# A four-layer graph network on one core: edge scores from the diagonal rightwards, the rest turned from them, and every order laid out anew

## The chip, the core and the metric

One core of one Trainium2 chip runs one launch of the kernel. The metric is the device time of that launch in microseconds (us). Before the change three runs took 2997.23, 3000.3 and 3004.21 us: a median of 3000.3.

## What is computed

32 graphs of 512 nodes with 256 features pass through four layers, each `x = x + layer(relu(layernorm(x)), adj)`. Cut to what matters here:

```python
# layers 0 and 3: graph attention with one head (scores f_i + f_j, leaky relu, mask, softmax, times Wh)
# layer 1: multi-head attention with 8 heads of 32, masked by adj
# layer 2: scores by type of edge
def edge_score(a):
    s = jnp.einsum('bid,bjd->bij', hidden * a, hidden)   # s[i, j] == s[j, i]
    return jax.nn.leaky_relu(s, LEAKY_SLOPE)
alpha = jnp.where(adj == 1, edge_score(a0), NEG_INF)     # types 2 to 4 do not occur in this adj
out = softmax(alpha) @ hidden
```

The sum over features of `hidden[i] * a * hidden[j]` is symmetric in i and j. The adjacency holds zeros and ones, so the branches for the types 2 to 4 are not taken.

## The kernel before, in words

Everything of a graph lies on chip. The 512 nodes are four tiles of 128 partitions; a full 512 by 512 matrix is four banks of PSUM, one a tile of rows. The work is cut into some 280 named steps a graph, and each engine has a list of steps written out by hand (PE_ORDER, DVE_ORDER, ACT_ORDER, POOL_ORDER, SP_ORDER) that it goes through once a pass. A step carries a stage, and in pass n it works on graph n minus stage, so several graphs are in flight: while one is in layers 2 and 3, the next is in layer 1 and the one after it in layer 0. The middle passes are a hardware loop; the six before it and the five behind it are written out with the stages that are live. Engines meet by semaphores alone, one for each family of steps (class Done). BANK_TABLE says which of the eight PSUM banks each TensorE step fills, and a step waits until the bank's former content has been read (`await_empty`).

TensorE (PE) does the products (`products`, L1191) and turns tiles by products with the identity (`turn`, L1185); the mixes of layer 1 stand at L1279. VectorE (DVE) and ScalarE (ACT) empty the banks. An f32 product shows twice in the trace, one record for each of its two passes through the array, and a turned block of 128 by 128 shows once.

The steps around the change, in the order in which a pass meets them on PE before:

- `output` (layer 1 ends), then `gather 0 0`, `0 1`, `0 3` (layer 0 of the next graph: attention times Wh), 4 products of 257 columns each.
- `turn 2 1` and `turn 2 0`: the normalised nodes of layer 2 (hs, written by ACT's `relu 2`, L779) are turned, 8 blocks. ACT copies them to hT (`turn_copy`, L790) and scales them by a0 into `ha` (`edge_scale`, L765).
- `gather 0 2`, the last tile of layer 0, and `census`, one turned block that counts edge types.
- `edge 2, 0, 3, 1`: per tile of rows two products of 512 columns, ha by hT, 8 in all. DVE takes each bank into `edge` where the mask says so (`edge_take`, L924).
- `turn 1 0`, `turn 1 1`: the normalised nodes of layer 1 of the next graph, and then `qk`, four times two products of 512 columns.

`relu 1`, on which `turn 1` waits, stands at the end of a chain through all engines that begins with the four `gather 0` banks: DVE inverts the row sums (`elu_scale`, L990), ACT makes the two parts of the elu from each bank (`elu_parts`, L819 and L820), DVE merges them for two tiles at once (`elu_merge`, L996) and adds x (`elu_add`, L1005), takes mean and variance (`stats`, `moments`, L944 to L952), GpSimd (POOL) makes the inverse deviation (`rstd`, L718), and ACT normalises (`relu`, L779).

Of the kernel before, what the change touches and what calls it, by code (L numbers as in the profile page):

```python
# [37 lines left out]
PE_ORDER = [  # L38
    (2, "census"), (2, "edge", 2), (2, "edge", 0), (2, "edge", 3), (2, "edge", 1), (2, "edge_rest"), (1, "turn", 1, 0),
    (1, "turn", 1, 1), (1, "qk", 0), (1, "qk", 1), (1, "qk", 3), (1, "qk", 2), (2, "edge_turn", 2), (2, "edge_turn", 3),  # L40
    (2, "edge_turn", 0), (2, "edge_turn", 1), (1, "v", 1), (2, "edge_gather", 3), (2, "edge_gather", 2),
    (1, "scores", 0, 3, 0), (1, "scores", 0, 0, 1), (1, "scores", 0, 0, 0), (2, "edge_gather", 1), (1, "scores", 0, 1, 1),
    (2, "edge_gather", 0), (1, "scores", 0, 2, 1), (1, "probs_turn", 0, 0, 1), (1, "probs_turn", 0, 0, 0),
    (1, "scores", 0, 2, 0), (1, "probs_turn", 0, 1, 1), (1, "probs_turn", 0, 3, 0), (1, "v", 0),
    (1, "probs_turn", 0, 2, 0), (0, "turn", 0, 0), (1, "scores", 0, 1, 0), (0, "turn", 0, 1), (1, "scores", 0, 3, 2),
    (1, "scores", 0, 0, 2), (2, "turn", 3, 0), (1, "scores", 0, 1, 2), (1, "scores", 0, 2, 2), (2, "turn", 3, 1),
    (0, "project", 0, 0), (2, "project", 3, 0), (2, "project", 3, 2), (2, "project", 3, 1), (2, "project", 3, 3),
    (1, "scores", 0, 3, 1), (1, "probs_turn", 0, 1, 0), (2, "target", 3), (2, "peak", 3), (1, "scores", 0, 1, 3),
    (1, "scores", 0, 3, 3), (1, "probs_turn", 0, 2, 1), (1, "scores", 0, 0, 3), (0, "project", 0, 2),
    (1, "probs_turn", 0, 1, 2), (1, "probs_turn", 0, 3, 1), (1, "scores", 1, 1, 0), (1, "probs_turn", 0, 3, 2),  # L50
    (1, "scores", 0, 2, 3), (1, "mix", 0, 0), (1, "mix", 0, 1), (1, "probs_turn", 0, 0, 2), (1, "probs_turn", 0, 2, 2),
    (1, "scores", 1, 0, 0), (0, "project", 0, 1), (0, "project", 0, 3), (1, "probs_turn", 0, 1, 3),
    (1, "probs_turn", 0, 0, 3), (1, "probs_turn", 0, 3, 3), (1, "scores", 1, 0, 3), (1, "scores", 1, 3, 0),
    (0, "target", 0), (1, "mix", 0, 2), (1, "probs_turn", 0, 2, 3), (1, "scores", 1, 0, 1), (1, "scores", 1, 2, 0),
    (0, "peak", 0), (1, "probs_turn", 1, 0, 0), (2, "gather", 3, 2), (1, "scores", 1, 2, 1), (2, "gather", 3, 0),
    (1, "probs_turn", 1, 1, 0), (1, "scores", 1, 1, 1), (1, "scores", 1, 3, 1), (1, "mix", 0, 3),
    (1, "probs_turn", 1, 2, 0), (1, "probs_turn", 1, 0, 1), (1, "probs_turn", 1, 2, 1), (1, "probs_turn", 1, 3, 0),
    (1, "scores", 1, 2, 2), (1, "spread", 0), (1, "scores", 1, 1, 2), (1, "probs_turn", 1, 1, 1), (2, "gather", 3, 3),
    (1, "scores", 1, 1, 3), (1, "scores", 1, 0, 2), (1, "probs_turn", 1, 3, 1), (1, "scores", 1, 3, 3),
    (1, "scores", 1, 3, 2), (1, "mix", 1, 0), (1, "scores", 1, 2, 3), (1, "probs_turn", 1, 0, 2),  # L60
# [1288 lines left out]
```

## Time and profile before

| | before |
|---|---|
| median of three runs | 3000.3 us |
| profiled execution: its own time, its span | 3001.66 us, 2999.9 us |
| busy: PE, DVE, ACT, POOL | 2829.9 us (94%), 2343.8 (78%), 2271.9 (76%), 349.1 (12%) |
| PE idle ahead of turned hs, released by ACT's relu (L779) | 65.5 us, 66 times |
| PE idle ahead of `qk`, released by ACT's copies to hT (L790) | 26.5 us, 34 times |
| PE idle ahead of `edge`, released by ACT's ha (L765) | 13.0 us, 32 times |

The profile is of one execution. An engine's row gives its busy time; ends of matmuls are modelled and overlap the next one's start, so that the step from one start to the next is the better measure of what a matmul costs. A waiting engine's row names what released it.

### The profile page before, as it was taken

How to read it: one execution, taken by the hardware profiler on the slowest of the kernel's cores; microseconds unless marked ns; L12 is line 12 of the kernel's file. 1: busy time of each engine (PE TensorE's matmuls, PEld its weight loads, DVE VectorE, ACT ScalarE, POOL GpSimd, SP SyncE). 2: the span in 40 equal slices, each digit the busy share in tenths (PEclk: the TensorE clock that was granted, in tenths of full speed). 3: DMA queues.
4: the chain of work that ended last, by engine and by line, in shares of the span. 5: the costliest groups of instructions: out<-in, count | busy, mean ns of one | idle time of the engine just before them, and what ended most of it. 6: DMA issues, size and time to landing. Idle time of an engine off the chain costs nothing. (4 is left out here: it accounts for less than half of the span.)

```text
span 2999.9 us, 65689 instructions
## 1 busy us (share of the span) xinstructions
PE 2829.9 (94%) x21620; PEld 2160.5 (72%) x21620; DVE 2343.8 (78%) x6234; ACT 2271.9 (76%) x5250; POOL 349.1 (12%) x362
## 2 busy tenths in 40 slices
PE   5899999999999999999999999999999999999985
PEld 3677777777777777777777777777777787777764
DVE  3687788888778888778888778888778888778873
ACT  2788777888777888777888777888777888777872
POOL 1011110111110111110111110111110111110100
PEclk8999999999999999999999999999999999999997
DMA  2223221222221222221222221222221222221210
GB/s 74 71 72 85 72 85 40 68 77 84 70 84 38 66 77 84 70 84 38 66 77 84 70 84 38 66 77 84 70 84 39 66 77 84 70 84 41 58 64 8
DMA packets 223949, 204.74 MB, mean 68 GB/s; under 512 B 82304, under 2 KB 199296, under 8 KB 223872
## 3 DMA queue, kind: packets, MB, share of 16 engines
q1 hardware_dynamic: 221664, 201.66, 22.7%
q10 hardware_dynamic: 2208, 2.10, 0.2%
q8 instruction: 43, 0.70, 0.1%
q14 instruction: 34, 0.28, 0.0%
HBM read 103.03 MB, written 50.33 MB: 51 GB/s over the span
## 5 line engine op out<-in xcount | busy, mean ns | idle before, releaser
L831 ACT ACTIVATE row_scores<-row_scores,rowmin 128x512 f32<-128x512 f32 x1024 | 736.6, 729 | 34.0 <-DVE rowmin L1041 33.6
L1041 DVE CUSTOM_DVE_ANT_0 row_scores<-bank,mask 128x512 f32<-128x512 f32 x1024 | 674.6, 686 | 58.5 <-PE bank L1191 19.3
L1185 PE MATMUL bank<-ident,row_scores 128*128 128x128 f32 x4096 | 552.2, 275 | 4.8 <-DVE z_hi L968 2.8
L1185 PEld LDWEIGHTS bank<-ident,row_scores 128*128 128x128 f32 x4096 | 470.3, 141 | 89.2 <-issue 30.6
L840 ACT COPY attend_probs<-bank 128x512 f32<-128x512 f32 x768 | 420.0, 588 | 8.3 <-PE bank L1185 4.5
L718 POOL TENSOR_TENSOR rstd<-veps,minus_half 128x4 f32<-128x4 f32 x128 | 130.2, 1017 | 2518.3 <-DVE veps L952 2518.3
L1191 PE MATMUL bank<-ks,qs 96*128 96x512 f16 x1024 | 340.7, 382 | 7.1 <-DMA ks<-head_parts 4.0
L779 ACT ACTIVATE hs<-xs,norm_bias,rstd 128x256 f32<-128x256 f32 x384 | 199.0, 591 | 178.3 <-POOL norm_bias L721 178.3
L1279 PE MATMUL bank<-attend_probs,values 128*32 128x128 f32 x8192 | 268.2, 276 | 0.0
L1191 PE MATMUL bank<-wh,back_probs 128*128 128x257 f32 x1024 | 251.1, 389 | 9.9 <-DVE back_probs L984 9.9
L1191 PE MATMUL bank<-w_scored,hT 128*128 128x258 f32 x1024 | 251.5, 389 | 2.8 <-ACT hT L790 1.3
L1279 PEld LDWEIGHTS bank<-attend_probs,values 128*32 128x32 f32 x8192 | 210.5, 110 | 60.2 <-issue 40.6
L1191 PE MATMUL bank<-wh,front_probs 128*128 128x257 f32 x1024 | 234.9, 383 | 9.6 <-DVE front_probs L984 9.6
L1191 PE MATMUL bank<-hT,ha 128*128 128x512 f32 x512 | 231.2, 605 | 13.0 <-ACT ha L765 13.0
L1191 PE MATMUL bank<-hs,back_probs 128*128 128x256 f32 x1024 | 238.7, 381 | 0.8 <-DVE back_probs L1138 0.8
L1191 PEld LDWEIGHTS bank<-w_scored,hT 128*128 128x128 f32 x1024 | 192.2, 193 | 42.0 <-DVE rowmin L1041 10.1
L1191 PEld LDWEIGHTS bank<-wh,back_probs 128*128 128x128 f32 x1024 | 188.8, 192 | 46.0 <-DVE back_probs L984 10.3
L1191 PEld LDWEIGHTS bank<-hs,back_probs 128*128 128x128 f32 x1024 | 195.8, 191 | 34.3 <-DVE back_probs L1138 1.1
L1191 PEld LDWEIGHTS bank<-wh,front_probs 128*128 128x128 f32 x1024 | 193.7, 192 | 36.3 <-DVE front_probs L984 9.8
L1185 PE MATMUL bank<-ident,hs 128*128 128x128 f32 x1024 | 150.6, 281 | 66.0 <-ACT hs L779 65.5
L831 ACT ACTIVATION_READ_ACCUMULATOR row_scores<-row_scores,rowmin 128x1 f32 x1024 | 207.8, 203 | 0.0
L1185 PEld LDWEIGHTS bank<-ident,hs 128*128 128x128 f32 x1024 | 117.7, 143 | 123.9 <-ACT hs L779 69.2
(105 smaller groups left out, 4544.6 us busy)
## 6 DMA issues: line engine op xcount, KB each, us to landing
adj_in<-in_adj SPq DMA_DIRECT2D x32, 1024.0 KB, 6.8
qs<-head_parts SPq DMA_DIRECT2D x192, 128.0 KB, 3.0
ks<-head_parts SPq DMA_DIRECT2D x192, 128.0 KB, 2.8
x_new<-in_x SPq DMA_DIRECT2D x32, 512.0 KB, 3.8
head_parts<-hi SPq DMA_DIRECT2D x64, 256.0 KB, 2.1
head_parts<-lo SPq DMA_DIRECT2D x64, 256.0 KB, 2.4
adjc<-adjc SPq DMA_DIRECT2D x32, 512.0 KB, 7.4
adjT<-adjT SPq DMA_DIRECT2D x32, 512.0 KB, 2.8
```

What stands on the lines that cost most here:

```text
L718: nc.gpsimd.tensor_tensor(rstd[:, l], veps[:, l], minus_half[:, :], ALU.pow).then_inc(pool_chain, 1)
L779: last = nc.scalar.activation(hs[i][:, t], x[:, t], ACT.Relu, bias=norm_bias[:, l, t:t + 1], scale=rstd[:, l, t:t + 1])
L831: nc.scalar.activation(row_scores[:, slot], row_scores[:, slot], ACT.Exp, scale=-1.0, bias=rowmin[:, gr, n:n + 1], accum_out=row_den[:, gr ...
L840: nc.scalar.copy(attend_probs[:, (gr * NT + t) % P_SLOTS, hh], banks[bank_of["probs_turn", gr, hh, t]][:, :]).then_inc(probs_copied[gr].se ...
L1041: nc.vector.tensor_tensor_reduce(out=row_scores[:, slot_of(gr, hh, t)], in0=banks[bank_of["scores", gr, hh, t]][:, :], in1=mask[0][:, t], ...
L1185: last = nc.tensor.transpose(bank[:, t * P:(t + 1) * P], src(t), ident[:, :])
L1191: last = nc.tensor.matmul(bank[:, a * width:(a + 1) * width], lhsT, rhs, start=(n == 0), stop=(n == len(sums) - 1))
L1279: last = nc.tensor.matmul(bank[hh * HD:(hh + 1) * HD, t * P:(t + 1) * P], values[:, q, e:e + HD], attend_probs[:, (gr * NT + t) % P_SLOTS, ...
```

## The change

- `edge t` makes only the columns from its own tile rightwards: 512, 384, 256 and 128 columns for the tiles 0 to 3, where all four had 512.
- New on DVE: `edge_keep t` for the tiles 0, 1, 2 copies what lies right of the diagonal block from the bank into `raw_edge` in SBUF (384, 256 and 128 columns).
- New on PE: `edge_mirror t` for the tiles 1, 2, 3 turns the blocks that are missing on the left from `raw_edge` into the same bank, 6 blocks in all. It waits for the keeps of all tiles up to its own by their count; as tile 0 is kept last, `edge_mirror 1` waits for all three.
- `edge_take t` waits for `edge_mirror t` (tile 0 for `edge 0`).
- `ha` has one half in place of two, `over` is gone: `count_over_one` writes its unused result into the mask of layer 2 and waits until that is free, and `edge_mask` waits for it.
- All five orders and the bank table are new. The loop starts at another step; the sequence that follows is in the main the same, with steps changed about.

```diff
+        raw_edge = [sb(f"raw_edge{t}", [P, N - (t + 1) * P], F32) for t in range(NT - 1)]
...
                     if name == "edge_mask":
                         edge_taken.wait(dve, graph - 1)
                         adjc_copied.wait(dve, graph)
+                        counted.wait(dve, graph)
                         type_mask(0).then_inc(edge_masked.sem, 1)
+                    if name == "edge_keep":
+                        t, = args
+                        edge_filled.wait(dve, graph, ("edge", t))
+                        nc.vector.tensor_copy(raw_edge[t][:, :], banks[bank_of["edge", t]][:, (t + 1) * P:]
+                                              ).then_inc(edge_kept.sem, 1)
                     if name == "edge_take":
                         t, = args
-                        filled = edge_filled.count(dve, graph, ("edge", t))
+                        made, whole = (edge_mirrored, ("edge_mirror", t)) if t else (edge_filled, ("edge", t))
+                        filled = made.count(dve, graph, whole)
...
                         if edge_filled.first(step):
                             edge_scaled.wait(pe, graph)
-                        product(now, step, N, edge_terms(0, t)).then_inc(edge_filled.sem, 1)
+                        bank = await_empty(pe, now, step)
+                        for k in range(DC):
+                            last = nc.tensor.matmul(bank[:, t * P:], ha[:, k, t * P:(t + 1) * P], hT[1][:, k, t * P:],
+                                                    start=(k == 0), stop=(k == DC - 1))
+                        last.then_inc(edge_filled.sem, 1)
+                    if name == "edge_mirror":
+                        t, = args
+                        edge_kept.wait(pe, graph, *(("edge_keep", r) for r in range(min(t + 1, NT - 1))))
+                        for r in range(t):
+                            last = nc.tensor.transpose(banks[bank_of["edge", t]][:, r * P:(r + 1) * P],
+                                                       raw_edge[r][:, (t - r - 1) * P:(t - r) * P], ident[:, :])
+                        last.then_inc(edge_mirrored.sem, 1)
```

How the orders move, at three places of a pass. A row is a source line, an operation, what it writes and reads (buffer numbers left out), the size written and how many follow each other; line numbers of the changed kernel are larger by up to 15.

First, PE from the layer-1 output to `qk` (`ha` by hT are the edge scores, `front_probs` the gathers of layer 0, `over_one` the census; the branch for more edge types, which is not taken, is left out). Before:

```order
L1191 MATMUL bank<-woT,heads 128x256 x8
L1191 MATMUL bank<-wh,front_probs 128x257 x12
L1185 MATMUL bank<-ident,hs 128x128 x8
L1191 MATMUL bank<-wh,front_probs 128x257 x4
L1236 MATMUL bank<-ident,over_one 128x128
L1191 MATMUL bank<-hT,ha 128x512 x8
L548 TENSOR_LOAD more_types
...
L1185 MATMUL bank<-ident,hs 128x128 x8
L1191 MATMUL bank<-hT,wqT 128x512 x2
```

And of the change:

```order
L1206 MATMUL bank<-woT,heads 128x256 x8
L1206 MATMUL bank<-wh,front_probs 128x257 x12
L1200 MATMUL bank<-ident,hs 128x128 x8
L1251 MATMUL bank<-ident,over_one 128x128
L1206 MATMUL bank<-wh,front_probs 128x257 x4
L1313 MATMUL bank<-hT,ha 128x256 x2
L1313 MATMUL bank<-hT,ha 128x384 x2
L1313 MATMUL bank<-hT,ha 128x512 x2
L1321 MATMUL bank<-ident,raw_edge 128x128 x3
L1313 MATMUL bank<-hT,ha 128x128 x2
L1321 MATMUL bank<-ident,raw_edge 128x128 x3
...
L1200 MATMUL bank<-ident,hs 128x128 x8
```

The census goes ahead of the last gather, the tiles 2, 1 and 0 are made before the first mirror, and nothing else has moved between the two turns of hs.

Second, ACT over the same stretch (`hs` first is `relu 2`, the pair elu_pos and elu_exp is one `elu_parts`, `ha` is `edge_scale`, the last `hs` is `relu 1`). Before:

```order
L819 ACTIVATE elu_pos<-bank,rcp 128x256
L820 ACTIVATE elu_exp<-bank,rcp 128x256
L779 ACTIVATE hs<-xs,norm_bias,rstd 128x256 x4
L819 ACTIVATE elu_pos<-bank,rcp 128x256
L820 ACTIVATE elu_exp<-bank,rcp 128x256
L790 COPY hT<-bank 128x512 x2
L765 ACTIVATE ha<-hT,edge_a 128x512 x2
L819 ACTIVATE elu_pos<-bank,rcp 128x256
L820 ACTIVATE elu_exp<-bank,rcp 128x256
L819 ACTIVATE elu_pos<-bank,rcp 128x256
L820 ACTIVATE elu_exp<-bank,rcp 128x256
...
L779 ACTIVATE hs<-xs,norm_bias,rstd 128x256 x4
```

And of the change:

```order
L823 ACTIVATE elu_pos<-bank,rcp 128x256
L824 ACTIVATE elu_exp<-bank,rcp 128x256
L783 ACTIVATE hs<-xs,norm_bias,rstd 128x256 x4
L823 ACTIVATE elu_pos<-bank,rcp 128x256
L824 ACTIVATE elu_exp<-bank,rcp 128x256
...
L794 COPY hT<-bank 128x512 x2
L823 ACTIVATE elu_pos<-bank,rcp 128x256
L824 ACTIVATE elu_exp<-bank,rcp 128x256
L769 ACTIVATE ha<-hT,edge_a 128x512 x2
L823 ACTIVATE elu_pos<-bank,rcp 128x256
L824 ACTIVATE elu_exp<-bank,rcp 128x256
```

`edge_scale` changes places with the third `elu_parts`; the fourth, of the tile gathered last, stays behind both.

Third, PE around the mixes of layer 1 (L1279 before, L1294 of the change; 16 instructions are one `mix` of a tile, 32 are two in a row). Before, one of the two places with two in a row:

```order
L1191 MATMUL bank<-ks,qs 128x512
L1279 MATMUL bank<-attend_probs,values 32x128 x32
L1185 MATMUL bank<-ident,row_scores 128x128 x8
```

And of the change, the same mixes:

```order
L1206 MATMUL bank<-w_scored,hT 128x258 x2
L1294 MATMUL bank<-attend_probs,values 32x128 x16
L1206 MATMUL bank<-ks,qs 128x512
...
L1206 MATMUL bank<-ks,qs 128x512 x2
L1294 MATMUL bank<-attend_probs,values 32x128 x16
L1206 MATMUL bank<-ks,qs 128x512
L1294 MATMUL bank<-attend_probs,values 32x128 x16
```

The eight mixes of a graph stood in six groups and stand in eight now; the last pair of layer 1 is parted in the same way, by the turn of the row sums (`spread 1`).

## Rows read from the trace of the kernel before

**Rows 1.** One pass by stretches: us, busy PE PEld DVE ACT POOL, PEclk, DMA share, GB/s

```profile
1400.68:1490.62 89.94, 87.29 (x676) 66.87 (x676) 72.93 (x196) 70.86 (x165) 10.87 (x11) 1.00 0.24 70
```

**Rows 2.** Census, line L1236: duration ns min/median/max, first and last start us

```profile
L1236 PE MATMUL bank<-ident,over_one x32: 271/271/445, 142.0 to 2928.0; 128*128 128x128 f32 x32
```

**Rows 3.** PE in order of time between two passes: start us, us, instructions, [idle before]

```profile
1487.30 1.09 PE L1185 MATMUL bank<-ident,hs 128*128 128x128 f32 x8 [0.67 <-ACT hs L779]
1488.23 1.90 PE L1191 MATMUL bank<-wh,front_probs 128*128 128x257 f32 x8
...
1490.62 7.13 PE L1191 MATMUL bank<-hT,ha 128*128 128x512 f32 x16 [0.38 <-ACT ha L765]
1498.54 1.09 PE L1185 MATMUL bank<-ident,hs 128*128 128x128 f32 x8 [0.80 <-ACT hs L779]
1500.43 1.98 PE L1191 MATMUL bank<-hT,wqT 128*128 128x512 f32 x4 [0.80 <-ACT hT L790]
```

**Rows 4.** ACT in order of time, the same stretch

```profile
1488.05 1.07 ACT L790 COPY hT<-bank 128x512 f32<-128x512 f32 x2
1489.15 1.33 ACT L765 ACTIVATE ha<-hT,edge_a 128x512 f32<-128x512 f32 x2
1490.39 0.45 ACT L819 ACTIVATE elu_pos<-bank,rcp 128x256 f32<-128x256 f32 x1
...
1491.11 0.47 ACT L819 ACTIVATE elu_pos<-bank,rcp 128x256 f32<-128x256 f32 x1
```

**Rows 5.** DVE in order of time, the same stretch

```profile
1491.97 0.69 DVE L996 SCALAR_TENSOR_TENSOR elu_exp<-elu_exp,elu_pos 128x512 f32<-128x512 f32 x1 [0.80 <-ACT elu_exp L820]
...
1494.77 0.16 DVE L952 TENSOR_SCALAR veps<-mv 128x4 f32<-128x4 f32 x1
```

**Rows 6.** PE in order of time: turned blocks, and products of 256 columns

```profile
1507.40 1.91 PE L1185 MATMUL bank<-ident,edge 128*128 128x128 f32 x16
...
1510.87 3.62 PE L1191 MATMUL bank<-hs,back_probs 128*128 128x256 f32 x16
```

**Rows 7.** PE in order of time around three groups of mixes (L1279)

```profile
1445.59 1.95 PE L1279 MATMUL bank<-attend_probs,values 128*32 128x128 f32 x64
1447.47 1.09 PE L1185 MATMUL bank<-ident,row_scores 128*128 128x128 f32 x8
...
1466.12 0.60 PE L1191 MATMUL bank<-ks,qs 96*128 96x512 f16 x2
1466.56 0.60 PE L1185 MATMUL bank<-ident,row_scores 128*128 128x128 f32 x4
1466.99 0.60 PE L1191 MATMUL bank<-ks,qs 96*128 96x512 f16 x2
1467.52 1.08 PE L1279 MATMUL bank<-attend_probs,values 128*32 128x128 f32 x32
1468.53 0.39 PE L1191 MATMUL bank<-ks,qs 96*128 96x512 f16 x1
...
1473.95 2.09 PE L1279 MATMUL bank<-attend_probs,values 128*32 128x128 f32 x64
1475.96 2.00 PE L1191 MATMUL bank<-wh,back_probs 128*128 128x257 f32 x8
```

**Rows 8.** PE in order of time: projections to Wh in a long and a short row

```profile
1435.92 4.79 PE L1191 MATMUL bank<-w_scored,hT 128*128 128x258 f32 x20
...
1448.62 1.91 PE L1191 MATMUL bank<-w_scored,hT 128*128 128x258 f32 x8
```

**Rows 9.** The last pass, PE in order of time: edge scores of the last graph

```profile
2930.14 10.19 PE L1191 MATMUL bank<-hT,ha 128*128 128x512 f32 x16 [1.68 <-ACT ha L765]
```

**Rows 10.** PE in the second graph's pass, after an idle stretch

```profile
110.16 1.09 PE L1185 MATMUL bank<-ident,row_scores 128*128 128x128 f32 x4 [2.08 <-DVE z_hi L968]
```

**Rows 11.** Two stretches of 4 us, columns as in rows 1

```profile
108.00:112.00 4.00, 1.92 (x7) 1.00 (x6) 3.36 (x12) 4.00 (x12) 0.00 (x0) 0.76 0.00 0
1497.00:1501.00 4.00, 2.40 (x12) 1.19 (x11) 3.18 (x6) 2.48 (x5) 2.37 (x1) 1.00 0.00 0
```

More of the change, by code:

```diff
@@ L38 @@
 PE_ORDER = [
[L39 to L58, printed above, removed]
@@ L64 @@
-    (0, "gather", 0, 0), (0, "gather", 0, 1), (0, "gather", 0, 3), (1, "turn", 2, 1), (1, "turn", 2, 0),
-    (0, "gather", 0, 2),
+    (2, "scores", 1, 1, 2), (2, "scores", 1, 1, 3), (2, "scores", 1, 3, 2), (2, "probs_turn", 1, 1, 1),
+    (2, "scores", 1, 0, 2), (2, "probs_turn", 1, 2, 0), (3, "gather", 3, 3), (2, "scores", 1, 0, 3),
+    (2, "scores", 1, 2, 2), (2, "probs_turn", 1, 3, 1), (2, "probs_turn", 1, 2, 1), (2, "mix", 1, 0),
+    (2, "scores", 1, 2, 3), (2, "probs_turn", 1, 0, 2), (2, "probs_turn", 1, 1, 2), (2, "scores", 1, 3, 3),
@@ new lines @@
+    (2, "mix", 1, 1), (2, "probs_turn", 1, 3, 2), (2, "probs_turn", 1, 0, 3), (2, "probs_turn", 1, 2, 2),
+    (2, "spread", 0), (2, "probs_turn", 1, 3, 3), (2, "probs_turn", 1, 2, 3), (2, "probs_turn", 1, 1, 3),
+    (2, "mix", 1, 2), (2, "spread", 1), (2, "mix", 1, 3), (3, "gather", 3, 1), (2, "output", 0), (2, "output", 1),
+    (1, "gather", 0, 1), (1, "gather", 0, 3), (1, "gather", 0, 0), (2, "turn", 2, 0), (2, "turn", 2, 1), (2, "census"),
+    (1, "gather", 0, 2), (2, "edge", 2), (2, "edge", 1), (2, "edge", 0), (2, "edge_mirror", 1), (2, "edge_mirror", 2),
@@ L153 @@
-    "target": {(3,): 0, (0,): 1},
-    "peak": {(3,): 4, (0,): 2},
-    "mix": {(0, 0): 3, (1, 0): 6},
-    "gather": {(3, 2): 7, (3, 0): 5, (3, 3): 6, (3, 1): 2, (0, 0): 1, (0, 1): 0, (0, 3): 6, (0, 2): 2},
-    "spread": {(0,): 5, (1,): 1},
-    "output": {(1,): 1, (0,): 6},
+    "scores": {(1, 1, 2): 3, (1, 1, 3): 5, (1, 3, 2): 7, (1, 0, 2): 6, (1, 0, 3): 7, (1, 2, 2): 3, (1, 2, 3): 5,
[4 rows of a table added]
+    "probs_turn": {(1, 1, 1): 4, (1, 2, 0): 0, (1, 3, 1): 4, (1, 2, 1): 6, (1, 0, 2): 3, (1, 1, 2): 7, (1, 3, 2): 4,
[4 rows of a table added]
@@ new lines @@
+    "gather": {(3, 3): 2, (3, 1): 6, (0, 1): 2, (0, 3): 5, (0, 0): 0, (0, 2): 1, (3, 2): 2, (3, 0): 4},
+    "mix": {(1, 0): 2, (0, 0): 1},
+    "spread": {(0,): 5, (1,): 4},
+    "output": {(0,): 0, (1,): 7},
+    "turn": {(2, 0): 6, (2, 1): 4, (1, 0): 4, (1, 1): 0, (0, 1): 6, (3, 1): 7, (3, 0): 5, (0, 0): 0},
+    "census": {(): 6},
+    "edge": {(2,): 3, (1,): 0, (0,): 7, (3,): 6},
+    "qk": {(1,): 0, (0,): 1, (2,): 3, (3,): 4},
+    "edge_turn": {(1,): 1, (0,): 6, (2,): 7, (3,): 0},
+    "v": {(1,): 2, (0,): 7},
```

173 lines of the change are left out of this document (93 added, 80 removed), and 16 rows, old and new, of the table BANK_TABLE.

## The prediction, made before the changed kernel had run

> **What bounds the kernel now.** I first read the stretches of one pass: TensorE is busy 87.29 of 89.94 us, VectorE 72.93, ScalarE 70.86 [rows 1]. The census, once a graph, starts 32 times between 142.0 and 2928.0 us [rows 2], so 31 passes take (2928.0 - 142.0) / 31 = 89.87 us each, 2786 us together; the filling before and the draining behind are the rest. Then I read TensorE in order of time between two passes [rows 3]. The reader should see four waits there, 0.67, 0.38, 0.80 and 0.80 us, together 2.65 us, which is 89.94 less 87.29: all of TensorE's idle time in a pass lies around the edge scores, and in the remaining 77 us it never stops. So a pass has two parts with different limits. From `qk` to the outputs, TensorE's own work sets the time. From the outputs to `turn 1`, it waits for chains through the other engines. What matters for the change is which of the two the edge scores lie in.
>
> They lie in the second. The edge products start at 1490.62 and last 7.13 us, then TensorE waits 0.80 us for the `hs` of layer 1 before it can turn them at 1498.54 [rows 3]. That `hs` does not depend on the edge scores. Its chain comes from the gathers of layer 0: ScalarE makes the last elu parts from 1491.11 on, behind `edge_scale` and another tile's parts [rows 4], VectorE merges them at 1491.97 and has mean and variance at 1494.77 [rows 5], and GpSimd and ScalarE take the rest up to 1498.54.
>
> **The edge products.** 16 records of 512 columns take 7.13 us, 0.45 each [rows 3]; 16 of 256 columns take 3.62, 0.23 each [rows 6]; 384 columns I put between them, at 0.34. Tiles 2, 1 and 0 have four records each: 4 x (0.23 + 0.34 + 0.45) = 4.1 us. Tile 3 has four of 128 columns, which the trace does not show as a product: at least a turned block, 1.91 / 16 = 0.12 [rows 6], at most a product of 256, 0.23, hence 0.5 to 0.9 us. The six mirrored blocks are turned blocks, 6 x 0.12 = 0.7. The sum is 5.3 to 5.7 us against 7.13: TensorE works 1.4 to 1.8 us less in a pass, 42 to 54 us in 30 passes.
>
> **Why I count that as nothing.** Walk the stretch from `turn 2` at 1487.30, which the change reaches in the same way, the outputs, three gathers and `relu 2` standing as before. ScalarE's copies start at 1488.05, the second 0.48 later; the elu parts that now follow start at 1489.01 and take the 0.72 us between 1490.39 and 1491.11; `edge_scale` runs from 1489.73, its two starts 1.24 us together (1489.15 to 1490.39), and the last elu parts start at 1490.97, not 1491.11 [rows 4]. The chain to `turn 1` is therefore 0.14 us shorter, and it ends at 1498.40. TensorE gets `ha` 1.47 us after 1489.73 (1490.62 less 1489.15), at 1491.2, and ends the tiles 2, 1, 0 at 1495.3. Then it must wait for VectorE to keep tile 0: 384 columns, below the 0.69 us of a 512-column instruction [rows 5], say 0.5, with 0.2 us of handing over on either side, so 1496.1 to 1496.2. The keeps of the tiles 1 and 2 hide in this: VectorE ends the variance at 1494.9 and is free. Mirrors, tile 3 and the last mirrors take 1.2 to 1.6 us, to 1497.4 or 1497.8. TensorE then stands before `turn 1` 0.6 to 1.0 us early. The 1.4 to 1.8 us that it saved have become waits: for `ha` (0.6 more), for the keep (0.9), and again for `hs`. What I book is the chain alone, -0.14 us a pass. If the cover were gone, that is, if the chain ended earlier than TensorE does, the margin of 0.6 to 1.0 us is what could still come through.
>
> The later takes (tile 3 ends about 0.3 us later than the last take did) are followed by the row maxima without the statistics that stood between, which gives the time back before the edge probabilities are turned. `edge_mask`'s new wait is for a ScalarE instruction that ends some 5 us ahead of it; the dropped second half of `ha` and `over` free memory, not time.
>
> **The other stretch.** From `qk` to the outputs TensorE never stops, so there each gap adds. Parting mixes costs something: two in a row take 1447.47 - 1445.59 = 1.88 us, one alone 1468.53 - 1467.52 = 1.01, so parting the first pair adds 0.14; the second pair takes 2.01 (1473.95 to 1475.96) and parting adds 0.01. Every group also has a gap ahead: the same two score products take 0.53 us to the next start ahead of a mix (1466.99) and 0.44 ahead of turned blocks (1466.12), so 0.09 a group [rows 7]. Two more groups: 0.15 + 0.18 = +0.33 us a pass.
>
> The same work in another order also meets ScalarE and VectorE at other places. Before, one such place is visible: 20 records of projection take 4.79 us where 8 take 1.91, that is 0.24 us of short waits inside a row without a marked idle time [rows 8]. In the new order I followed the steps of layer 1 by these durations and found four places where TensorE comes 0.1 to 0.3 us early: `turn 3 1` (after `relu 3`), `project 3 2` (after the copies of the turned blocks, only four steps behind them), `probs_turn 0 2 3` and `scores 1 0 2` (its bank). Together 0.3 to 0.9 us where 0.24 stood. A walk of 77 us is not good to 0.3 us, so I take +0.2 with ends at -0.3 and +0.9.
>
> **The sum.** -0.14 + 0.33 + 0.2 = +0.39 us a pass, in 30 passes +11.7 us. In the last pass nothing else runs, and there the edge products are on the path: 10.19 us for 16 records [rows 9]; ten sixteenths of the columns are 6.4, and 0.9 for the keep and 1.2 to 1.8 for tile 3's share of handing over and mirrors come back, so -1 to -2, taken as -1. Together +10.7. The profiled execution took 3001.66 us, 1.4 above the median of 3000.3: 3012.4 by the profile, 3011 against the median. With the ends (-0.14 + 0.33 - 0.3 = -0.1; -0.14 + 0.33 + 0.9 = +1.1) the forecast covers 2995 to 3033. Some 0.2% of the time, 6 us, is what three runs can tell from no change.
>
> **The rivals.**
>
> *The saved work comes through.* If the chain behind `relu 1` ended 0.6 to 1.0 us earlier than I place it, TensorE's shorter work would set `turn 1`. For it: the margin is there, and the last gather itself ends about 1 us before ScalarE turns to its parts. Against it: ScalarE takes its list in order, and both `edge_scale` and the other parts stand ahead. It decides from `turn 1` following `turn 2` by less than 11.1 us (11.24 before [rows 3]). Price: 30 x (0.14 + 0.6 to 1.0) = 22 to 34 us with the mixes paid at +10, so 2975 to 2988; if all 1.8 us came, 2955.
>
> *The short waits go.* If the new order meets none of the four places and loses the 0.24 us too, a pass gives -0.14 + 0.33 - 0.24 = -0.05: about 2998, no change.
>
> *The clock falls.* Behind an idle stretch of 2.08 us [rows 10] the granted clock of a 4 us stretch was 0.76 [rows 11], so its lower level, 1.2 GHz, stood there for 4 x 0.24 x 2 = 1.9 us; with two idle times of 0.80 us between 1497 and 1501 it stayed at 1.00 [rows 11]. The change has three waits of 0.6 to 1.1 us between 1490 and 1500, with short work between. Each fall costs half the time at the lower level, 1 to 2 us: in every third pass +15, 3026; in every pass 3040 to 3070. [...] The steady passes before bear idle times of this size at full clock, so I give it little.
>
> **How the numbers follow.** The forecast's mechanism gets 0.77: with its spread, 0.03 of that lies below 2994.3, 0.28 within 6 us of 3000.3, 0.46 above. The saved work coming through gets 0.12, all faster. The waits that go get 0.04, no change. The clock gets 0.07, slower. Faster 0.15, the same 0.32, slower 0.53. The range 2984 to 3034 leaves out most of the saved work (0.09), and the high ends of the clock and of the waits (0.09).
>
> **What would show it.** Right: `turn 1` again waits for `hs` 0.6 us or more; a wait of 0.6 to 1.0 us between the edge products of tile 0 and the first mirror, and one of about 1 us for `ha`; 11.1 us from `turn 2` to `turn 1`; TensorE busy some 1.2 us less in a pass, the pass no shorter. Eight groups of mixes with a gap each. Wrong: no wait at `turn 1`, a pass under 89.6 us, a clock under 1.00 in the middle passes, or one wait over 1 us between `qk` and the outputs.

## The result and the profile after

The changed kernel takes 3034.8 us (median of 4 runs, 3031.1 to 3037.6) where the kernel before takes 3001.6 (median of 4): 1.0111 times as long, with a 95% interval of 1.0094 to 1.0129. It is 33 us slower. Slower had the highest chance, but the forecast was 11 us (3011), and the time lies 0.8 us above the range.

The first view is the census of the changed kernel, once a graph, against [rows 2]: duration in ns (min/median/max), first and last start in us.

```profile
L1251 PE MATMUL bank<-ident,over_one x32: 294/294/448, 140.9 to 2961.1; 128*128 128x128 f32 x32
```

The profiled span grew from 2999.9 to 3029.3 us. The first census comes 1.1 us earlier, what follows the last one is 3.7 us shorter (68.2 instead of 71.9), and the 31 passes between take 90.97 us on average instead of 89.87: 34 us more. All of the loss is in the passes, but they are not alike. 23 of 31 take 90.3 to 90.4 us, and the last one 89.9. Seven take 1.7 to 5.9 us more, together 20 us. The next view is the changed kernel by stretches: an undisturbed pass, a long one, and 12 us around `turn 1` in either; columns as in rows 1.

```profile
1059.40:1149.73 90.33, 85.90 (x681) 66.95 (x681) 73.96 (x198) 70.38 (x165) 11.29 (x11) 1.00 0.22 70
1511.07:1604.31 93.24, 88.86 (x682) 68.44 (x682) 73.98 (x198) 70.54 (x165) 11.29 (x11) 0.96 0.20 67
1154.00:1166.00 12.00, 9.52 (x36) 5.17 (x37) 9.95 (x19) 7.80 (x17) 0.84 (x2) 1.00 0.17 60
1515.00:1527.00 12.00, 9.44 (x28) 5.23 (x28) 8.69 (x18) 5.41 (x12) 1.17 (x2) 0.72 0.11 39
```

Against [rows 1], TensorE's busy time in an undisturbed pass fell by 1.39 us (87.29 to 85.90), and from census to census the pass grew by 0.40 (89.93 to 90.33). In the long pass the granted clock is 0.96, and in the 12 us around its `turn 1` it is 0.72: for over half of them TensorE had its lower level, 1.2 GHz. Before, no stretch between 113.5 and 2922.7 us was below full clock. Now each of the seven long passes has one, in six of them right behind `turn 1`.

TensorE in order of time in the undisturbed pass, the stretch of [rows 3] with the first output product ahead of it (start us, us, instructions, [idle before]):

```profile
1135.97 3.62 PE L1206 MATMUL bank<-woT,heads 128*128 128x256 f32 x16
...
1145.96 1.09 PE L1200 MATMUL bank<-ident,hs 128*128 128x128 f32 x8 [1.17 <-ACT hs L783]
1147.38 0.29 PE L1251 MATMUL bank<-ident,over_one 128*128 128x128 f32 x1 [0.33 <-ACT hT L794]
1147.51 1.90 PE L1206 MATMUL bank<-wh,front_probs 128*128 128x257 f32 x8
1149.73 4.14 PE L1313 MATMUL bank<-hT,ha 128*128 128x256 f32 x12 [0.33 <-ACT ha L769]
1154.60 0.55 PE L1321 MATMUL bank<-ident,raw_edge 128*128 128x128 f32 x3 [0.72 <-DVE raw_edge L1100]
1154.98 0.61 PE L1313 MATMUL bank<-hT,ha 128*128 128x128 f32 x4
1155.43 0.49 PE L1321 MATMUL bank<-ident,raw_edge 128*128 128x128 f32 x3
1157.08 1.09 PE L1200 MATMUL bank<-ident,hs 128*128 128x128 f32 x8 [1.16 <-ACT hs L783]
1158.90 1.98 PE L1206 MATMUL bank<-hT,wkT 128*128 128x512 f32 x4 [0.73 <-ACT hT L794]
```

Before, the first output product stood here:

```profile
1477.80 3.62 PE L1191 MATMUL bank<-woT,heads 128*128 128x256 f32 x16
```

From `turn 2` to `turn 1` it is 11.12 us (11.24 before), with the work shorter and the waits longer: for the kept block 0.72, for `hs` of layer 1 1.16. But `turn 2` itself now waits 1.17 us for its `hs`, not 0.67. From the first output product to `turn 2` it is 9.99 us where it was 9.50, and that alone is more than the pass's 0.40. GpSimd and VectorE, in order of time just ahead of it, show why:

```profile
1141.94 1.44 POOL L722 TENSOR_TENSOR rstd<-veps,minus_half 128x4 f32<-128x4 f32 x1 [52.09 <-DVE veps L960]
...
1153.63 1.01 POOL L722 TENSOR_TENSOR rstd<-veps,minus_half 128x4 f32<-128x4 f32 x1 [9.97 <-DVE veps L960]
```

```profile
1141.70 0.16 DVE L960 TENSOR_SCALAR veps<-mv 128x4 f32<-128x4 f32 x1
...
1141.85 0.67 DVE L928 TENSOR_SCALAR mask<-adjc 128x2048 int16<-128x2048 bf16 x1
```

Before:

```profile
1483.78 1.02 POOL L718 TENSOR_TENSOR rstd<-veps,minus_half 128x4 f32<-128x4 f32 x1 [48.05 <-DVE veps L952]
```

```profile
1488.68 0.67 DVE L920 TENSOR_SCALAR mask<-adjc 128x2048 int16<-128x2048 bf16 x1
```

The same `rstd` takes 1.01 us for layer 1 and 1.44 for layer 2. Beside the longer one runs VectorE's `edge_mask`, which the new order puts close behind the moments of layer 2. Before, it stood long after that `rstd`.

One of the seven long passes has a cause of its own. VectorE in order of time in the pass that begins at 321.6:

```profile
381.52 0.48 DVE L1173 SCALAR_TENSOR_TENSOR result<-bank,rcp,xs 128x256 f32<-128x256 f32 x1
385.34 0.69 DVE L1059 COPY attend_probs<-bank 128x512 f32<-128x512 f32 x1 [3.34 <-issue]
```

VectorE stands still for 3.34 us and waits for nothing that the profile shows. TensorE waits 3.04 us for it, and the clock falls there. This comes once, in the filling passes, which have code of their own.

### The profile page after: what moved, and what is told of

Same layout as the page of the kernel before. It is cut to its first block, busy times and chain, and to the rows that moved or that the text cites. A ratio compares the mean times of both kernels' runs of the same rounds, so it can differ in the third digit from the quotient of the medians.

```text
span 3029.3 us, 66718 instructions
## 1 busy us (share of the span) xinstructions
PE 2797.9 (92%) x21812; PEld 2166.6 (72%) x21812; DVE 2376.5 (78%) x6330; ACT 2258.7 (75%) x5250; POOL 362.1 (12%) x362
## 4 chain that ended last, share of the span: by engine, by line
PE 76%; ACT 9%; DVE 6%; POOL 3%; issue 2%; ACTq 0%; DMA 0%; POOLq 0%; SPq 0%; DVEq 0%
PE bank L1206 44%; PE bank L1200 22%; PE bank L1294 8%; ACT hs L783 4%; POOL rstd L722 3%; ACT hT L794 2%; DVE stats L952 2%; ACT ha L769 1%; DVE mv L957 1%; ACT elu_exp L824 1%; DVE xs L1082 1%; DVE elu_exp L1004 1%; DVE xs L1013 1%; POOL norm_bias L725 0%; ACT elu_pos L823 0%
## 5 line engine op out<-in xcount | busy, mean ns | idle before, releaser
L1200 PE MATMUL bank<-ident,row_scores 128*128 128x128 f32 x4096 | 572.3, 275 | 4.6 <-ACT row_scores L835 3.8
L1200 PEld LDWEIGHTS bank<-ident,row_scores 128*128 128x128 f32 x4096 | 478.2, 141 | 91.9 <-issue 20.8
L844 ACT COPY attend_probs<-bank 128x512 f32<-128x512 f32 x768 | 430.6, 595 | 13.8 <-PE bank L1200 9.2
L722 POOL TENSOR_TENSOR rstd<-veps,minus_half 128x4 f32<-128x4 f32 x128 | 143.3, 1120 | 2202.2 <-DVE veps L960 2202.2
L1294 PE MATMUL bank<-attend_probs,values 128*32 128x128 f32 x8192 | 277.6, 276 | 3.1 <-DVE attend_probs L1059 3.0
L1294 PEld LDWEIGHTS bank<-attend_probs,values 128*32 128x32 f32 x8192 | 209.4, 110 | 67.0 <-issue 35.1
L1206 PE MATMUL bank<-hs,back_probs 128*128 128x256 f32 x1024 | 231.4, 379 | 0.8 <-ACT back_probs L882 0.8
L835 ACT ACTIVATION_READ_ACCUMULATOR row_scores<-row_scores,rowmin 128x1 f32 x1024 | 217.1, 212 | 0.0
L1059 DVE COPY attend_probs<-bank 128x512 f32<-128x512 f32 x256 | 176.1, 688 | 40.2 <-PE bank L1200 27.4
```

Of the source, the lines that this page charges most:

```text
L722: nc.gpsimd.tensor_tensor(rstd[:, l], veps[:, l], minus_half[:, :], ALU.pow).then_inc(pool_chain, 1)
L835: nc.scalar.activation(row_scores[:, slot], row_scores[:, slot], ACT.Exp, scale=-1.0, bias=rowmin[:, gr, n:n + 1], accum_out=row_den[:, gr ...
L844: nc.scalar.copy(attend_probs[:, (gr * NT + t) % P_SLOTS, hh], banks[bank_of["probs_turn", gr, hh, t]][:, :]).then_inc(probs_copied[gr].se ...
L1059: nc.vector.tensor_copy(attend_probs[:, (gr * NT + t) % P_SLOTS, hh], banks[bank_of["probs_turn", gr, hh, t]][:, :]).then_inc(probs_moved[ ...
L1200: last = nc.tensor.transpose(bank[:, t * P:(t + 1) * P], src(t), ident[:, :])
L1206: last = nc.tensor.matmul(bank[:, a * width:(a + 1) * width], lhsT, rhs, start=(n == 0), stop=(n == len(sums) - 1))
```

## The experiments

My theory after the comparison, A: the loss has three parts, `edge_mask` beside `rstd` (0.4 us a pass), half clock behind the waits around the edge scores (13 to 15 us), and a few us once in the filling passes. The rivals: B, the parted mixes and short waits make the 0.40, as predicted; C, the clock falls because of the longer wait ahead of `turn 2`, or because of the orders, or whatever TensorE does there.

### e1: edge_mask moved

```diff
-    (2, "elu_scale", 1), (3, "edge_mask"), (2, "elu_scale", 0), (2, "elu_scale", 3), (2, "masks"), (2, "elu_merge", 0),
-    (3, "count_types"), (2, "elu_add", 0), (2, "elu_scale", 2), (2, "stats", 1, 0), (2, "stats", 1, 1),
+    (2, "elu_scale", 1), (2, "elu_scale", 0), (2, "elu_scale", 3), (2, "masks"), (2, "elu_merge", 0), (3, "edge_mask"),
+    (3, "count_types"), (2, "elu_add", 0), (2, "elu_scale", 2), (2, "stats", 1, 0), (2, "stats", 1, 1),
```

> The changed kernel with one VectorE step moved: edge_mask stands behind elu_merge 0, no longer right behind the moments of layer 2. Theory A (VectorE's mask of 2048 16-bit elements runs beside GpSimd's rstd of layer 2 and slows it from 1.02 to 1.44 us): rstd 1.02 us again, TensorE's wait for hs before turn 2 falls from 1.17 to about 0.7, an undisturbed pass from 90.33 to 89.9, 30 x 0.45 = 13 us less: about 3021, with some 6 half-clock stretches left. Theory B (the +0.40 us a pass is the parted mixes and short waits between qk and the outputs, as predicted): no change, 3035. Theory C (the clock falls because of the longer wait ahead of turn 2): the falls go too, about 3003.

Measured: 3036.4 us, 1.0116 of before (1.0101 to 1.0130), the same as the changed kernel. GpSimd's `rstd` in the view by groups (busy us, mean ns, idle before), `turn 2` in order of time, then an undisturbed pass and 12 us around `turn 1` of another (columns as in rows 1):

```profile
L722 POOL TENSOR_TENSOR rstd<-veps,minus_half 128x4 f32<-128x4 f32 x128 | 129.8, 1014 | 2204.7 <-DVE veps L960 2204.7
```

```profile
1146.49 1.09 PE L1200 MATMUL bank<-ident,hs 128*128 128x128 f32 x8 [0.72 <-ACT hs L783]
```

```profile
1150.26:1240.15 89.89, 85.89 (x681) 66.97 (x681) 73.87 (x198) 70.38 (x165) 10.85 (x11) 1.00 0.21 70
1519.00:1531.00 12.00, 10.11 (x29) 4.75 (x28) 8.38 (x16) 7.18 (x16) 0.00 (x0) 0.86 0.05 19
```

`rstd` is back at 1.01 us (mean 1014 ns; 1120 in the changed kernel, where one of four is slowed), the wait ahead of `turn 2` at 0.72, the undisturbed pass at 89.90, so the first part of A holds and B falls. All 14 traces of this document bear it out: `rstd` takes 1.38 us or more in the 107 places of 1792 where `edge_mask` runs beside it, and at most 1.03 in all others. One of the 107 stands in the kernel before, in its last pass (1.38 us from 2922.20), where I could have read the price. But the time did not move, because half clock now stands behind `turn 1` in 16 passes instead of 6. In the profiled executions some 13 us are won by the pass and some 18 lost behind `turn 1`. That also speaks against C in its first form: the wait ahead of `turn 2` became shorter and the falls more.

### e2: TensorE kept busy in the waits

```diff
+            def fill(n):
+                for _ in range(n):
+                    nc.tensor.matmul(banks[5][:, :], ha[:, 0, 0:P], hT[1][:, 0], start=True, stop=True)
...
                         last.then_inc(edge_filled.sem, 1)
+                        if t == 0:
+                            fill(1)
...
                         last.then_inc(edge_mirrored.sem, 1)
+                        if t == NT - 1:
+                            fill(2)
```

> The changed kernel with three further products of 512 columns on TensorE in each pass, 1.3 us, whose result is read by nobody: one in the wait for the kept block, two in the wait ahead of turn 1. Theory A (about 14 to 20 of the 33 us are half-clock stretches that follow the waits around the mirrors): no half clock behind turn 1, steady passes still 90.3 us, 14 to 18 us faster than the changed kernel: 3016 to 3021, although it does more. Rival (the long passes have another cause, the clock falls whatever TensorE does there): 3035 or, where the filling is not covered, up to 30 x 1.3 = 39 us more, 3074.

Measured: 3027.2 us, 1.0094 (1.0079 to 1.0109). No stretch between 81 and 2948 us is below full clock. A filling product is two records, so that I had added 2.6 us a pass, not 1.3: 0.4 us of it found no cover, a pass takes 90.70 (90.33 in the changed kernel), and 30 x 0.4 = 12 us of the gain of about 20 went there. The clock follows what TensorE does in these waits; e7 repeats this with less filling.

### e3: full width in the new orders

The mirrors and kept blocks leave the orders, and each edge product has all columns again:

```diff
-                            last = nc.tensor.matmul(bank[:, t * P:], ha[:, k, t * P:(t + 1) * P], hT[1][:, k, t * P:],
+                            last = nc.tensor.matmul(bank[:, :], ha[:, k, t * P:(t + 1) * P], hT[1][:, k],
```

> The changed kernel with one part undone: all 16 edge products again over 512 columns, no kept blocks, no mirrors; the new orders and bank table stay. Theory A (the new orders cost 0.40 us a pass, the symmetric scores cost only through the clock): turn 1 still follows turn 2 by 11.1 us, no half clock in the steady passes, 3012 to 3018. Rival 1 (the saved TensorE work does come through): 1.4 us a pass more, 3077. Rival 2 (all is in the orders): 3035 with the same half-clock stretches.

Measured: 3027.9 us, 1.0094 (1.0079 to 1.0108). TensorE in order of time:

```profile
1146.58 1.09 PE L1196 MATMUL bank<-ident,hs 128*128 128x128 f32 x8 [1.16 <-ACT hs L779]
...
1150.36 7.13 PE L1309 MATMUL bank<-hT,ha 128*128 128x512 f32 x16 [0.33 <-ACT ha L765]
1157.69 1.09 PE L1196 MATMUL bank<-ident,hs 128*128 128x128 f32 x8 [0.21 <-ACT hs L779]
```

`turn 1` follows `turn 2` by 11.11 us with 7.13 us of edge products as with about 5.1 us of products and mirrors: what the symmetric scores save does not reach the pass (90.36, the changed kernel's 90.33). In the steady passes the clock never falls. The time is 10 us above what I expected, for the filling passes lose 12 us here, with waits of TensorE of 1.4 to 3.0 us that e4, in the old orders, does not show behind 131 us. No run takes these waits apart. So the new orders cost nearly as much without the symmetric scores as the whole change does (1.0111), without a fall of the clock in the steady passes.

### e4: the symmetric scores alone, in the orders of before

```diff
-    (2, "census"), (2, "edge", 2), (2, "edge", 0), (2, "edge", 3), (2, "edge", 1), (2, "edge_rest"), (1, "turn", 1, 0),
+    (2, "census"), (2, "edge", 2), (2, "edge", 1), (2, "edge", 0), (2, "edge_mirror", 1), (2, "edge_mirror", 2),
+    (2, "edge", 3), (2, "edge_mirror", 3), (2, "edge_rest"), (1, "turn", 1, 0),
```

> The other part alone: the kernel before with its orders and bank table, with the symmetric edge scores put in (products right of the diagonal, kept blocks, mirrors; four banks of the edge scores changed so that turn 1 meets none still in use). Theory A: turn 1 follows turn 2 by 11.2 us as before, an undisturbed pass is 89.9 us, and half-clock stretches appear behind the mirrors in some passes: 3003 to 3025. Rival 1 (saved work comes through): 2955 to 2970. Rival 2 (all of the loss is in the orders): 3001, full clock throughout.

Measured: 3029.3 us (3016.0 to 3031.5), 1.0090 (1.0076 to 1.0105). TensorE in order of time, and 12 us around `turn 1` in this pass and in the one before (columns as in rows 1):

```profile
1504.52 1.09 PE L1200 MATMUL bank<-ident,hs 128*128 128x128 f32 x8 [0.67 <-ACT hs L783]
...
1508.48 4.14 PE L1313 MATMUL bank<-hT,ha 128*128 128x256 f32 x12 [1.02 <-ACT elu_exp L824]
1513.27 0.55 PE L1321 MATMUL bank<-ident,raw_edge 128*128 128x128 f32 x3 [0.65 <-DVE raw_edge L1100]
...
1515.75 1.09 PE L1200 MATMUL bank<-ident,hs 128*128 128x128 f32 x8 [1.16 <-DVE edge L932]
```

```profile
1515.00:1527.00 12.00, 10.45 (x43) 6.27 (x44) 9.68 (x20) 6.85 (x16) 2.36 (x1) 1.00 0.14 47
1423.50:1435.50 12.00, 10.54 (x32) 5.30 (x33) 8.16 (x17) 5.79 (x14) 2.36 (x1) 0.86 0.12 44
```

An undisturbed pass is 89.90 us and `turn 1` follows `turn 2` by 11.2, as before: saved work, nothing saved. The row names VectorE's `edge_take` as what ended the wait, since it empties the bank that `turn 1` fills here; it ends 0.07 us behind `hs` (1515.69 and 1515.62), so that both set `turn 1`. In 20 passes the clock falls behind `turn 1`, for 1.7 us each: 33 us. So in the old orders the symmetric scores alone bring nearly the whole loss, and by the clock. The two parts do not add up: e3 and e4 cost 28 and 27 us by their ratios, both together 33; with the new orders the clock falls in 6 passes and not in 20.

### e7: both remedies at once

e1's order with e2's filling cut to what the waits cover: 256 columns ahead of the mirrors, 512 ahead of `turn 1`.

```diff
+                nc.tensor.matmul(banks[5][:, 0:n], ha[:, 0, 0:P], hT[1][:, 0, 0:n], start=True, stop=True)
...
+                            fill(N // 2)
...
+                            fill(N)
```

> The changed kernel with edge_mask behind elu_merge 0 and with two idle products that nobody reads, small enough to lie inside the waits: one of 256 columns ahead of the mirrors (0.44 us of a wait of 0.72), one of 512 ahead of turn 1 (0.87 of 1.16). Theory A (loss = mask beside rstd, 0.44 us a pass, plus half-clock stretches behind the edge scores, plus a few us once for code that arrives late in the first four passes): rstd 1.02, pass 89.9 us throughout, no half clock after the fourth pass, 2999 to 3007, the same as the kernel before although TensorE does 1.3 us more in a pass. Rival (parted mixes and short waits still cost 0.3 to 0.5 a pass): 3010 to 3015 with a pass of 90.3.

Measured: 3005.4 us, 1.0019 (1.0010 to 1.0027). TensorE in order of time and over 12 us:

```profile
1412.87 0.59 PE L1215 MATMUL bank<-hT,ha 128*128 128x256 f32 x2
1413.76 0.55 PE L1326 MATMUL bank<-ident,raw_edge 128*128 128x128 f32 x3 [0.29 <-DVE raw_edge L1100]
...
1414.92 1.02 PE L1215 MATMUL bank<-hT,ha 128*128 128x512 f32 x2
1416.24 1.09 PE L1200 MATMUL bank<-ident,hs 128*128 128x128 f32 x8 [0.30 <-ACT hs L783]
```

```profile
1416.00:1428.00 12.00, 11.03 (x46) 6.79 (x47) 8.74 (x17) 7.46 (x17) 0.93 (x1) 1.00 0.17 58
```

A steady pass is 89.9 us (the longest 90.02), and none has a fall of the clock. 1.3 us more work a pass that nobody reads, and 31 us less than e1, which differs in nothing else. The remaining 5 us above before lie in three filling passes (4.4, 0.4 and 1.4 us over the steady pass). With this, A accounts for the loss; what lies behind its third part is not shown.

### e9: mixes as neighbours again

As e7, with `scores 0 3 3` drawn ahead of `mix 0 1`, and `spread 1` ahead of `mix 1 2`:

```diff
-    (2, "mix", 1, 2), (2, "spread", 1), (2, "mix", 1, 3), (3, "gather", 3, 1), (2, "output", 0), (2, "output", 1),
+    (2, "spread", 1), (2, "mix", 1, 2), (2, "mix", 1, 3), (3, "gather", 3, 1), (2, "output", 0), (2, "output", 1),
```

> As e7_mask_late_fill, with two pairs of mixes made neighbours again: one row of scores and one spread are drawn ahead of them (mix 0 1 and 0 2, mix 1 2 and 1 3), so that 8 groups become 6. Theory A (the price of a parted mix, 0.09 for each gap and 0.14 for a part, is right, and it was made up for by short waits that went): a steady pass 0.2 to 0.33 us shorter than the 89.90 of e7, 6 to 10 us in all, 2995 to 2999. Rival (the mixes cost nothing where they stand, the other stretch of the pass is as long as before for that reason): 89.9 and 3005 as e7.

Measured: 3024.2 us, 1.0076 (1.0062 to 1.0090), a steady pass 90.50. A miss: `spread 1` came too early. VectorE ends the values that it turns only then:

```profile
1488.62 0.65 PE L1200 MATMUL bank<-ident,rden_wide 128*128 128x128 f32 x4 [0.65 <-DVE rden_wide L1066]
```

By the start times around each place the neighbours gave back 0.14 us (first pair) and 0.07 (second, net of that wait), 0.21 and not 0.33. Of the first pair's 0.14 nothing reached the pass: short waits took it, and 3 us on TensorE stands 0.03 us later than in e7 (55.53 and 55.50 us from the census).

### e5, e6 and e8: the chain started earlier

e5 puts `gather 0 2` ahead of `turn 2` and its elu parts ahead of `edge_scale`, moves `edge_mask` out of the way of `rstd`, and puts `v 1` ahead of `edge_turn`; e6 also puts `turn 1` between edge products and mirrors; e8 is e5 with full width. The lines show the first of these moves.

```diff
-    (1, "gather", 0, 1), (1, "gather", 0, 3), (1, "gather", 0, 0), (2, "turn", 2, 0), (2, "turn", 2, 1), (2, "census"),
-    (1, "gather", 0, 2), (2, "edge", 2), (2, "edge", 1), (2, "edge", 0), (2, "edge_mirror", 1), (2, "edge_mirror", 2),
+    (1, "gather", 0, 1), (1, "gather", 0, 3), (1, "gather", 0, 0), (1, "gather", 0, 2), (2, "turn", 2, 0),
+    (2, "turn", 2, 1), (2, "census"), (2, "edge", 2), (2, "edge", 1), (2, "edge", 0), (2, "edge_mirror", 1), (2, "edge_mirror", 2),
```

> The changed kernel with the chain behind relu 1 started earlier: gather 0 2 ahead of turn 2, its elu parts ahead of the copies and edge_scale, the masks of VectorE ahead of elu_merge 0, v 1 ahead of edge_turn, census in bank 2. By theory A (the chain from gather 0 2 to relu 1 sets turn 1, not TensorE's work) turn 1 comes some 1.1 us earlier after the outputs than in the changed kernel (19.9 instead of 21.1 us) and a pass takes about 89.1 us: 2975 to 2985 at full clock; where the wait for ha, now in one piece of 2 to 2.7 us ahead of the edge products, lets the clock fall, 1.7 us more in each such pass, up to 3025. Rival (TensorE's own work or the edge scores' chain to edge_turn sets the pass): 89.9 us or more, 3000 and over.

> As e5_gather_first, and turn 1 stands between the edge products and the mirrors, in the wait for the kept block (bank 5 in place of bank 0, which a tile of the edge scores still holds). Theory A: qk starts 0.6 to 0.9 us earlier than in e5, but the mirrors end 1 us later, so that edge_turn waits for the edge probabilities by 0.4 us or more: a pass 0 to 0.5 us shorter than in e5. Rival (the edge probabilities were just in time): a pass as long as in e5 or 0.5 us longer.

> As e5_gather_first, with all edge products over 512 columns again, no kept blocks and no mirrors. It tells what the symmetric scores are worth once the chain behind relu 1 is shorter than TensorE's work. Theory A: turn 1 waits for the edge products, not for hs; turn 1 comes 1.2 to 1.8 us later than in e5, 30 x 1.4 = 42 us more than e5 at full clock. Rival (the symmetric scores save nothing there either): the same time as e5.

Measured: 3089.0 us (1.0300, 1.0277 to 1.0324), 3037.1 (1.0120, 1.0106 to 1.0135) and 3090.5 (1.0298, 1.0284 to 1.0311). e5, ScalarE and TensorE in order of time, and a stretch with the wait and what follows it (columns as in rows 1):

```profile
1546.53 2.07 ACT L783 ACTIVATE hs<-xs,norm_bias,rstd 128x256 f32<-128x256 f32 x4 [2.49 <-POOL norm_bias L725]
```

```profile
1529.87 3.62 PE L1206 MATMUL bank<-woT,heads 128*128 128x256 f32 x16
...
1544.09 5.83 PE L1313 MATMUL bank<-hT,ha 128*128 128x256 f32 x12 [2.68 <-ACT ha L769]
...
1565.05 3.69 PE L1206 MATMUL bank<-hs,back_probs 128*128 128x256 f32 x16 [0.82 <-ACT back_probs L882]
```

```profile
1541.20:1547.00 5.80, 3.12 (x8) 2.14 (x7) 3.90 (x14) 3.27 (x7) 1.21 (x2) 0.76 0.30 89
```

The chain is what I took it for: `hs` of layer 1 ends 18.7 us after the outputs start, 2.3 earlier than in the changed kernel. But the waits for `ha` have become one of 2.68 us, behind which the clock falls in nearly every pass (12 edge records last 5.83 us, not 4.14). With `v 1` ahead of `edge_turn` TensorE waits 0.82 us behind that, and the middle, from `turn 1` to the outputs, is 1.7 us longer in all; the rest of that is not taken apart. Waits put together cost more than the shorter chain gives. At full clock a pass of e8 takes 92.07 and one of e5 91.13, so there the symmetric scores are worth 0.9 us. In e6 `turn 1` fills the wait for the kept block: from the seventh census on its passes take 89.9 to 91.7 us where those of e5 take 91.1 to 94.2, far more than the 0 to 0.5 us that I expected, and the clock still falls in 15 of 25.

### e10, e11 and e12: useful work in the wait

e10 keeps e5's chain and moves `gather 3 3` of the graph before out of the middle into the wait for `ha`. For that the outputs get a buffer `xm` of their own. The edge tiles run 0 to 3, so that only the last keep could be waited for. `result 3` moves with its gather, and the store stands behind the load of x on SyncE's queue. e11 also moves `gather 3 0`, behind `qk 3`. e12 is e10 with full width.

```diff
-    (2, "scores", 1, 0, 2), (2, "probs_turn", 1, 2, 0), (3, "gather", 3, 3), (2, "scores", 1, 0, 3),
+    (2, "scores", 1, 0, 2), (2, "probs_turn", 1, 2, 0), (2, "scores", 1, 0, 3),
...
+    (2, "turn", 2, 1), (2, "census"), (3, "gather", 3, 3), (2, "edge", 0), (2, "edge", 1), (2, "edge", 2), (2, "edge", 3),
+    (2, "edge_mirror", 1), (2, "edge_mirror", 2), (2, "edge_mirror", 3), (2, "edge_rest"), (1, "turn", 1, 0), (1, "turn", 1, 1), (1, "qk", 1),
...
-            return x_new if l == 0 else xs[l // 2]
+            return (x_new, xs[0], xm, xs[1])[l]
```

> As e5_gather_first without its v 1 moved, and useful work in the wait for ha: gather 3 3 of the graph before stands between census and the edge products, and no longer in the middle of the pass. For that output_add writes a buffer of its own (4 KB a partition), which edge_add reads. Edge tiles in the order 0, 1, 2, 3, then the mirrors, so that no kept block is waited for. Theory A (the waits around the edge scores are the chain through the other engines and their length also lets the clock fall): qk follows the outputs by 20.9 us, not 22.9; the middle is 1.74 us shorter; edge_turn waits about 0.4 us; a pass 87 us at full clock throughout: 2905 to 2925. Rival 1 (ScalarE and VectorE bind in the middle once a gather has left it): 88 to 89 us a pass, 2940 to 2975. Rival 2 (the clock still falls behind the edge scores): 1.7 us more in each such pass, 2930 to 2975.

> As e10_gather3_fills, and gather 3 0 too is drawn out of the middle, to stand between qk 3 and edge_turn, where it covers the wait for the edge probabilities. Theory A: 0.4 us a pass less than e10, about 2895 to 2910. Rival (the middle then waits for ScalarE and VectorE): as e10 or up to 1 us a pass longer.

> As e10_gather3_fills (2976 us, where hs of layer 1 is ready 1.3 us ahead of turn 1), with all edge products over 512 columns again, no kept blocks and no mirrors: what the symmetric scores are worth where the chain behind relu 1 no longer sets turn 1. Theory A (TensorE's own work sets turn 1 there): edge products and mirrors of 5.3 us become 7.1 us, turn 1 comes 1.2 to 1.7 us later, a pass 90.2 to 90.7 us, 36 to 50 us in all: 3012 to 3026. Rival (the saved work hides there too): 89.0 us a pass, 2976.

Measured: e10 2976.3 us, 0.9917 of before (0.9904 to 0.9931), faster than both kernels; e11 3192.9 (1.0641, 1.0626 to 1.0655); e12 3036.7 (1.0122, 1.0105 to 1.0139). e10, a pass, and TensorE in order of time:

```profile
1397.60:1486.64 89.04, 85.83 (x681) 67.23 (x682) 73.78 (x198) 70.38 (x164) 10.86 (x11) 1.00 0.22 71
```

```profile
1459.49 0.60 PE L1208 MATMUL bank<-ks,qs 96*128 96x512 f16 x2 [1.03 <-DVE rowmin L1050]
...
1483.72 1.90 PE L1208 MATMUL bank<-wh,back_probs 128*128 128x257 f32 x8
1486.64 4.58 PE L1315 MATMUL bank<-hT,ha 128*128 128x512 f32 x16 [1.02 <-ACT ha L770]
1491.05 0.87 PE L1323 MATMUL bank<-ident,raw_edge 128*128 128x128 f32 x6
1492.38 1.06 PE L1202 MATMUL bank<-ident,hs 128*128 128x128 f32 x8 [0.46 <-issue]
```

`gather 3 3` (1483.72) fills the wait, the keep is waited for no more, and the steady passes are at full clock. A pass is 89.0 us where 87 was expected. The middle gave back little (68.99 instead of 69.23 us, not 1.74): without that gather TensorE waits 1.03 us for VectorE's row maxima, my first rival in part. In e12 a pass is 90.3 to 90.7 us: `turn 1` has no wait left there, and TensorE sets the time.

```profile
1427.80 7.13 PE L1313 MATMUL bank<-hT,ha 128*128 128x512 f32 x16 [1.02 <-ACT ha L768]
1434.76 1.04 PE L1200 MATMUL bank<-ident,hs 128*128 128x128 f32 x8
```

So once the chain is out of the way, the symmetric scores are worth 1.4 us a pass, some 43 of the 60 us between e10 and e12; the rest is in the filling passes and the last one. e11 takes 96 us a pass; its rows point to a queue, and no run moves the store to show it. SyncE in order of time, and TensorE:

```profile
1413.19 0.40 SPq L690 DMA_DIRECT2D out<-result  x1
1413.72 0.42 SPq L675 DMA_DIRECT2D head_parts<-hi  x1
```

```profile
1422.64 0.88 PE L1208 MATMUL bank<-ks,qs 96*128 96x512 f16 x3 [3.42 <-DMA ks<-head_parts]
```

The store, which waits for `result 0`, stands on that queue ahead of the parts of queries and keys, which were ready at 1409.2; I had moved the result and not asked who queues behind its store.

## Why the prediction was right or wrong

**The edge products.** Right: 12 records of three tiles last 4.14 us (4.1 predicted); tile 3's four take 0.45 from start to start (0.5 to 0.9 predicted, a little high). TensorE is busy 1.39 us less.

**"Why I count that as nothing."** Right, and the core of it: 11.12 us from `turn 2` to `turn 1` where 11.1 was predicted, with waits for the keep (0.72) and `hs` (1.16) where 0.6 to 1.0 each was predicted. e3 shows it from the other side: with all the work back `turn 1` comes no later. One wait was missed: `census` now stands behind `turn 2` in its bank and waits 0.33 us for a copy, which splits the wait for `ha`.

**"The outputs, three gathers and `relu 2` standing as before."** Wrong. `edge_mask` was looked at for the wait that it gained, not for what its new place lies beside. It made `rstd` longer and cost 0.44 us a pass (e1), the largest term of a steady pass, and the sum had none for it.

**"The other stretch."** Wrong in size: +0.33 for the mixes and +0.2 for short waits, and the stretch from `turn 1` to the outputs grew by 0.03 (69.20 to 69.23). e9 puts the mixes at about 0.2; the short waits then became less by about as much, close to what the rival "the short waits go" says. So the sum of +0.39 a pass met the measured +0.40 by two errors that cancel, and that is luck.

**The last pass.** The edge scores' share came as predicted, from their start to the first turned edge block 16.7 us instead of 17.8. The other 2.6 us came behind them, where half clock fell in other places.

**The clock.** This is the step that put the time out of the range: "The steady passes before bear idle times of this size at full clock, so I give it little." They bore 0.80 and 0.80 with 7 us of wide products ahead. The change put 0.72 and 1.16 around 1.3 us of short work ahead of `turn 1`, and took the wide products away. I had named the waits, their lengths and the price (1 to 2 us a fall; measured 1.7 to 2.9), and given the case 0.07 because single waits looked alike, without adding up how little TensorE does between them. With that work filled up again the falls are gone (e2, e7). The Trainium skill (TensorE: Matmul & The Clock Gate, "Why this matters for your kernels") advises against idle gaps between bursts of matmuls in mid-kernel, since they bring back half rate, but it means gaps longer than any single wait around the edge scores here (1.17 us at most). The trace shows falls at these shorter ones too, in some passes.

**The filling passes.** The sum took 30 equal passes and the last one, and had no term for what the new orders do in the passes that fill. They cost about 7 us.

Summed up over the profiled span: +12 us by 0.40 a pass, about +13 by half clock behind the edge scores, about +7 once in the filling passes (5.9 in the pass shown above, and a wait of 1.2 for a DMA at 538.7), -5 in the filling ahead of the first census and the last pass, and 2 us in the first passes that I do not assign: 29.

## What to carry to other kernels

Work taken from an engine that waits anyway turns into waiting; move the chain that ends the wait, or put useful work into it, and only then is the saving worth something (0.9 us a pass in e5 against e8 and 1.4 in e10 against e12, nothing in e4). Add up what TensorE does between short waits that follow each other, not only the longest of them: a filling product that nobody reads won 31 us here. When an order is laid out anew, ask of each moved instruction what runs beside it in its new place and who queues behind it.
